# Two-layer graph network: the second graph product in panels of 512 columns, with the steps' weights made inside it, and six column sums moved from TensorE to VectorE

### What is the reference?

```python
# layer 0: x is (3327, 256), adj is (3327, 3327) and sparse
A = adj + I;  d = rowsum(A) ** -0.5
x = x + relu((d[:, None] * A * d[None, :]) @ (layernorm(x) @ W0.T))
scores = layernorm(x) @ Wg.T + bg            # 8 experts, the best two of each node, softmax of the two
x = x + sum_e combine_e * (relu(layernorm(x) @ W1[e].T + b1[e]) @ W2[e].T + b2[e])
# layer 1
z = layernorm(x) @ W.T + b                   # then standardised by column, ddof = 1
z = (z - z.mean(0)) / (z.std(0) + 1e-6)
x = x + (dinv[:, None] * A * dinv[None, :]) @ z
h = layernorm(x)
for _ in range(30):
    h = h + 0.01 * tanh(h);  h = h * sigmoid(h)
    h = layernorm(h) * ln_w + ln_b;  h = h @ W.T + b
x = x + h
```

### What does the change do?

**Six sums.** `PE_SUMS` goes from 13 to 7 chunks. Groups 4 and 5 (counted from 0) lose two each, groups 6 and 7 one each; VectorE adds these chunks. Groups 5, 6 and 7 then have no sum by TensorE, so their `rowsum` copy and the L911 matmuls fall away.

**The second product** is a new function in code without loops. Panels have 512 columns: 6 of them and a last one of 256. The matrix is laid out a second time on the host for it (`wide`, `narrow`). Chunks are 512 KB, in a ring of 10; the split tiles are 8. The identity is added to the raw adjacency on VectorE, 8 turns ahead, so that nothing is added at a panel's end. The column scale is no longer multiplied into z: variance, root and reciprocal are made during the first panel, and ScalarE multiplies when it copies a panel out of PSUM, where features are on partitions. z is scaled by dinv alone, on VectorE, two turns ahead.

**The weights of the steps** are loaded behind chunk 13 and made in turns 40 to 56 of the product. `steps_block` gets them ready.

```diff
-        PE_SUMS = (0, 0, 3, 3, 3, 2, 1, 1, 0)
+        PE_SUMS = (0, 0, 3, 3, 1, 0, 0, 0, 0)
...
+def second_graph_block(nc, g, wide, narrow, z, squares, weights, ffn):
...
+        WT = 4
+        WIDE = WT * P
+        PANELS = (NT + WT - 1) // WT
+        SPLITS = 8
+        RING = 10
...
+            for n in range(PANELS * CHUNKS):
+                p, c, r = n // CHUNKS, n % CHUNKS, n % RING
+                if n >= RING:
+                    sp.wait_ge(lo_done, (n - RING + 1) * CT)
+                if width(p) == WIDE:
+                    sp.dma_start(raw[:, r, :], wide[n * P:(n + 1) * P, :]).then_inc(loaded[r], 16)
...
+                if n == CHUNKS:
+                    sp.dma_start(wt[:], wt_in.rearrange("(k p) n -> p k n", p=P)).then_inc(w_loaded, 16)
...
+            def evict(p):
+                v = width(p)
+                act.wait_ge(mm_done, (p + 1) * NT)
+                if p == 0:
+                    act.wait_ge(rinv_done, 1)
+                else:
+                    act.wait_ge(tr_done, p)
                 for d in range(KD):
...
+            for m in range(END):
+                if m < TURNS:
+                    split_high(m)
+                if ended(m, 6) is not None:
+                    evict(ended(m, 6))
+                if ended(m, 17) is not None:
+                    normalise(ended(m, 17))
+                if m == 2 * NT:
+                    act.wait_ge(w2_done, KD)
+                    act.activation(w2h[:], w2[:], ACT.Copy).then_inc(w2h_done, 1)
...
+            def add_to_x(p):
+                dve.wait_ge(tr_done, p + 1)
+                for i, t in enumerate(tiles_of(p)):
+                    last = dve.scalar_tensor_tensor(out=g.x[:, t, :], in0=psT[:, i, :], scalar=g.dinv1[:, t:t + 1],
+                                                    in1=g.x[:, t, :], op0=ALU.mult, op1=ALU.add)
+                last.then_inc(x_done, 1)
...
+            for m in range(AHEAD):
+                if m in DIAGONAL:
+                    add_identity(m)
+            for m in range(END):
+                if m + AHEAD in DIAGONAL:
+                    add_identity(m + AHEAD)
+                if m < TURNS:
+                    split_low(m)
+                if m + 2 < NT:
+                    scale_z(m + 2)
+                    rest_of_z(m + 2)
+                if m == 12:
+                    variance()
+                if m == 16:
+                    column_scale()
+                if m == NT + 16:
+                    weights_first()
+                if m == NT + 22:
+                    weights_second()
+                if m == 2 * NT + 4:
+                    weights_rest()
+                if ended(m, 8) is not None:
+                    add_to_x(ended(m, 8))
...
+            for m in range(END):
+                if m < TURNS:
+                    contract(m)
+                if m == 6:
+                    squares_by_feature()
+                if m == NT + 14:
+                    weight_sums()
+                if ended(m, 3) is not None:
+                    turn_back(ended(m, 3))
...
-            pe.wait_ge(wprep, 2)
-            for k in range(KD):
-                pe.matmul(delta, lbm[:, k, :], wt[:, k, :], start=(k == 0), stop=False)
-            for k in range(KD):
-                pe.matmul(delta, g.negones[:], wlw[:, k, :], start=False, stop=False)
-            pe.matmul(delta, g.ones[0:1, :], bias[0:1, :], start=False, stop=True).then_inc(delta_done, 1)
-            pe.wait_ge(w_ready, 3 * KD)
```

More of the change, by code:

```diff
@@ new lines, in second_graph_block @@
+        lbm = sb("ffn_lbm", [P, KD, P])
+        w2, w2h, w2l = ffn
+        wt_in, lw_in, lb_in, b_in = weights
+        acc = [ps(f"g1_acc{b}", [P, KD, 512]) for b in range(2)]
+        psT = ps("g1_psT", [P, WT, D])
+        psV = ps("g1_psV", [P, 512])
+        psW = ps("g1_psW", [P, 512])
+        loaded = [sem(f"chunk{r}") for r in range(RING)]
+        sh_done, sl_done = sem("sh"), sem("sl")
+        diag_done, hi_done, lo_done, mm_done = sem("diag"), sem("hi"), sem("lo"), sem("mm")
+        evicted, tr_done, x_done = sem("evicted"), sem("tr"), sem("x")
@@ L1600, in _, with squares_by_feature, weight_sums @@
-            run(pe, panel, finish)
+            def squares_by_feature():
+                for d in range(KD):
+                    last = pe.matmul(psV[:, d:d + 1], squares[0:1, d * P:(d + 1) * P], g.ones[0:1, 0:1], start=True,
+                                     stop=True)
+                last.then_inc(psV_done, 1)
+            def weight_sums():
+                delta = psW[:, 0:D]
+                pe.wait_ge(lbm_done, 1)
+                for k in range(KD):
+                    pe.matmul(delta, lbm[:, k, :], wt[:, k, :], start=(k == 0), stop=False)
+                for k in range(KD):
+                    pe.matmul(delta, g.negones[:], wlw[:, k, :], start=False, stop=False)
+                pe.matmul(delta, g.ones[0:1, :], bias[0:1, :], start=False, stop=True).then_inc(delta_done, 1)
@@ L2144, in _, with steps_block @@
                 last.then_inc(var_mm, 1)
[L2146 to L2159 removed]
+def steps_block(nc, g, ffn, h0, out):
     with ExitStack() as ctx:
```

717 lines of the change are left out of this document (176 added, 541 removed).

### What did one profiled run look like?

The page is one execution under the profiler, slowest core; times in us unless marked ns, Lnnn a source line. Parts: engine busy times, 40 slices in busy tenths (PEclk is TensorE's granted clock), DMA queues, the critical chain, the costliest instruction groups (busy, mean ns, idle before and its releaser), DMA issues. The chain is left out here.

```text
span 1973.6 us, 43344 instructions
## 1 busy us (share of the span) xinstructions
PE 1823.2 (92%) x13038; PEld 1752.9 (89%) x13038; DVE 1623.5 (82%) x4238; ACT 1361.6 (69%) x2750; POOL 952.9 (48%) x1711
## 2 busy tenths in 40 slices
PE   6899999829999999778999969999999999999997
PEld 4689999829999999767999958999999999999997
DVE  5788778639999999647666649999999999999996
ACT  5334455426666666345566548999999999999995
POOL 2000134535555555440000007777777777777774
PEclk9899999959999999988999989999999999999999
DMA  8775678238888888425666500000000000000002
GB/s 306 227 259 169 208 208 184 86 131 227 237 232 227 239 232 230 102 78 194 190 185 184 149 6 2 1 2 2 2 1 2 2 2 2 1 2 1 2 2 70
DMA packets 100976, 226.22 MB, mean 115 GB/s; under 512 B 21313, under 2 KB 51779, under 8 KB 92364
## 3 DMA queue, kind: packets, MB, share of 16 engines
q1 hardware_dynamic: 86220, 206.33, 33.1%
q0 software_dynamic: 14592, 17.91, 4.8%
HBM read 204.43 MB, written 19.75 MB: 114 GB/s over the span
## 5 line engine op out<-in xcount | busy, mean ns | idle before, releaser
L2334 PE MATMUL ffn_psH<-ffn_w2h,ffn_vTh 128*128 128x256 f32 x1320 | 392.9, 298 | 1.7 <-DVE ffn_u L2408 1.7
L2334 PE MATMUL ffn_psH<-ffn_w2h,ffn_vTl 128*128 128x256 f32 x1320 | 374.0, 283 | 0.0
L2334 PE MATMUL ffn_psH<-ffn_w2l,ffn_vTh 128*128 128x256 f32 x1320 | 373.5, 283 | 0.0
L2441 POOL TENSOR_SCALAR ffn_vn<-ffn_vn,ffn_rstd,ffn_shift 128x256 f32<-128x256 f32 x540 | 299.9, 560 | 20.5 <-issue 0.9
L2396 DVE BATCH_NORM_STATS2 ffn_stats<-ffn_vn 128x6 f32<-128x256 f32 x780 | 284.8, 407 | 25.0 <-ACT ffn_vn L2364 23.6
L2408 DVE SCALAR_TENSOR_TENSOR ffn_u<-ffn_th,ffn_psH 128x512 f32<-128x512 f32 x390 | 263.7, 676 | 3.3 <-ACT ffn_th L2361 3.3
L2334 PEld LDWEIGHTS ffn_psH<-ffn_w2h,ffn_vTh 128*128 128x128 f32 x1320 | 252.8, 191 | 2.8 <-DVE ffn_u L2408 2.0
L2334 PEld LDWEIGHTS ffn_psH<-ffn_w2l,ffn_vTh 128*128 128x128 f32 x1320 | 253.2, 192 | 0.8
L2334 PEld LDWEIGHTS ffn_psH<-ffn_w2h,ffn_vTl 128*128 128x128 f32 x1320 | 252.4, 191 | 0.0
L2364 ACT ACTIVATE ffn_vn<-ffn_u 128x512 f32<-128x512 f32 x390 | 248.5, 637 | 0.8 <-DVE ffn_u L2408 0.8
L2361 ACT ACTIVATE ffn_th<-ffn_psH 128x512 f32<-128x512 f32 x390 | 232.8, 597 | 2.7 <-PE ffn_psH L2297 2.7
(11 more groups left out here) (244 smaller groups left out, 5160.2 us busy)
## 6 DMA issues: line engine op xcount, KB each, us to landing
g_raw<-in_adjt SPq DMA_DIRECT2D x272, 384.0 KB, 4.3
moe_w1raw<-in_wall SPq DMA_DIRECT2D x33, 1024.0 KB
moe_w2raw<-in_wall SPq DMA_DIRECT2D x33, 1024.0 KB, 5.9
g_raw<-in_adjl SPq DMA_DIRECT2D x27, 256.0 KB, 2.7
moe_b<-in_eb SPq DMA_DIRECT2D x33, 128.0 KB
xn_rows<-rt_hn SPq DMA_DIRECT2D x8, 384.0 KB, 4.2
x_rows<-x SPq DMA_DIRECT2D x8, 384.0 KB, 4.8
out<-ffn_vn SPq DMA_DIRECT2D x12, 256.0 KB
```

What stands on the lines that cost most here:

```text
L2334: last = pe.matmul(psH[w % R][:, q * D:(q + 1) * D], a[:, w % R, q * KD + k, :], b[:, k, :], start=(k == 0 and j == 0), stop=(k == KD - 1 ...
L2441: last = pool.tensor_scalar(vn[:, t, :], vn[:, t, :], rstd[:, s:s + 1], shift[:, s:s + 1], ALU.mult, ALU.add)
```

### What were the times without the change?

| | us |
|---|---|
| median of 3 runs | 1975.71 |
| the profiled execution | 1975.35 |
| its span | 1973.6 |
| first product, its first sweep | to 226 |
| experts, first to last matmul | from 433 |
| second product, first to last matmul | 909.16 to 1153.54 |
| steps, from their first matmul | 1173.73 |

### What happened to the run time?

Run time went down by 1.4%.

The changed kernel takes 1949.33 us in the median of four runs (1947.75 to 1949.87), the kernel before 1976.03 beside it (1974.92 to 1977.10): ratio 0.9864, 95% interval 0.9847 to 0.9881. The forecast was 1949.5. The span of the profiled execution is 1946.0 us, 27.6 less than before.

A forecast was written before the change was run, and what follows sets the result against it. TensorE, busy for 92% of the 1973.6 us span, was taken to bound the kernel. -10.0 - 3.8 + 1.6 - 1.8 - 1.5 - 10.4 = -25.9 us gave 1949.5 us (0.62, own range 1943 to 1956; 1939 to 1961 with rivals).

The forecast's parts named there:

- Six sums, -10.0: First sweep, last five groups: moving six sums to VectorE gains 10.0 us, between 16.6 gained and 5.7 lost.
- VectorE paces the fifth and sixth group: First sweep: VectorE sets the pace in the groups that got two additions each; no separate size given.
- No half clock behind the shortened degree stretches: First sweep: falls to half clock behind three shortened degree stretches vanish; 5.1 us counted if they go.
- these three are the ones that get shorter: First sweep: the three degree stretches followed by half clock lose their row sum matmuls, 3.7 us together.
- VectorE's additions setting the sweep: First sweep, sign of being wrong: VectorE's additions pace it; as rival VectorE paces, 1957.5 us, chance 0.17.
- The root, -3.8: Ahead of the second product: what lies between two copies moves into the first panel, 3.8 us gained.
- The start, +1.6: First DMA to first matmul of the second product: 6.0 us instead of 4.4, 1.6 lost (bounds 0.3 and 3).
- The product, -1.8: Second product with panels of 512 columns: 242.6 us against 244.4, at 226.7 ns a wide matmul.
- The rival of the shorter wide matmul: Second product: the wide matmul takes 215.5 ns, 10.5 us more gained, 1939 us; chance 0.10.
- The cover in the first panel: Second product, first panel: VectorE's 1.51 us a turn is even with TensorE; up to 2 us if it paces.
- The tail and the weights, -12.7 to the first matmul of the steps: Behind the second product: 1.5 us gained in the tail, and the 11.2 us of making the steps' weights go.
- The 0.8 us that I had expected back in the first steps: First steps: TensorE comes from 7 us of idle time and runs longer at 1.2 GHz, 0.8 us lost.

The follow-up runs named there:

- the old sums: Changed kernel with the old PE_SUMS, all six chunks back on TensorE, everything else new: 1961.33 us, ratio 0.9922; run once more unchanged: 1960.56 us.
- the spread old sums: Changed kernel with the old PE_SUMS and degree matmuls spread over items 2, 3 and 4 of the next group: 1955.49 us against 1960.56 in one piece.
- the changed kernel's repetition: The changed kernel run once more, unchanged, on the same chip as the run that cut six additions: 1949.34 us.
- the cut additions: Changed kernel with the six additions given to VectorE cut to 2 columns each, part of the degree sums left out: 1946.82 us against 1949.34.

### Why was the prediction right?

By its own steps:

- **Six sums, -10.0.** The five groups lost 10.9 us, 0.7 were lost ahead of them and 0.6 behind. Where they came from: the same groups without a fall, from the two profiles of the old sums (20.07, 21.90, 23.72, 26.84, 20.76), take 113.3 us, so the four half-clock stretches of the kernel before cost 6.2 (1.5 to 1.6 each; I had counted three at 1.7), and the work that left TensorE brought 4.7. I had priced that work at 11.5 (7.8 and 3.7); at full clock TensorE's busy time went from 109.2 us (the spread old sums) to 99.5 (the changed kernel's repetition), 9.7. Of these, VectorE's additions kept back 2.6, by the run that cut them. The other 2.4 stayed lost there too; part of that may be the half-clock stretch in the fifth group of that profile (TensorE busy for 18.55 us instead of 17.10), and no run separates it. The sum was right, its parts were less so: the clock gave more and the work less. And 10.0 came from no row; I took it between bounds of 16.6 gained and 5.7 lost. That it fell within 0.4 us of the profile is in part luck, the more so as the number of falls changes from one execution to the next.
- **VectorE paces the fifth and sixth group.** Shown by the cut additions, and it does so in the seventh as well. "VectorE's additions setting the sweep" was also on my list of signs of being wrong; it came true in three of the five groups and costs 2.6 us. The falls that remain in the sixth group are free, those in the fifth only when they come early.
- **No half clock behind the shortened degree stretches.** Right in all profiles. The step rested on "these three are the ones that get shorter"; the spread run backs it, since the same matmuls in pieces were not followed by a fall either. Why the clock falls behind some long stretches and not behind others stays open. The Trainium skill ("TensorE: Matmul & The Clock Gate", section "HAM oscillation — how this bites in real kernels") puts the oscillation of the clock down to TensorE's idle time. In the two groups above that is 0.9 us with a fall and 0.9 us without.
- **The root, -3.8:** -3.83.
- **The start, +1.6:** +1.81.
- **The product, -1.8:** -3.1, and -2.5 in the repeated profile (241.6 us). The term that was off is the start at half clock. With the variance's 0.3 us I carried over 4.0 us for it; the first panel takes 2.3 more than its 156 matmuls at 226.7 ns (35.4). Its half-clock stretch ended 3.1 us behind its first matmul, before the change 5.7 us behind. The pitch was exact: 226.7 ns. The rival of the shorter wide matmul is out by 11 ns a matmul. The Trainium skill ("TensorE: Matmul & The Clock Gate", section "Back-to-back issue gap") gives columns over 2.4 GHz and 2.5 ns, 216 ns, for it; this trace differs. The weights took 2.6 instead of 2.2.
- **The cover in the first panel** ("even with TensorE") held, with VectorE busy for 36.76 of 37.64 us, and it was closer than the forecast made it look: at 384 columns VectorE's work on the low parts of the sources costs the panel 3.3 us.
- **The tail and the weights, -12.7 to the first matmul of the steps:** -12.8. The 0.8 us that I had expected back in the first steps did not come (799.86 and 799.80).

The sum of the steps was 1.7 us short of the profile's 27.6: 1.3 in the product, 0.9 in the first steps and 0.1 in front of them, less 0.4 that the sums and 0.2 that the start fell short. The median moved by 26.7 us, the profiled execution was the fastest of its four.

### What carries over to other kernels?

Before moving work off the engine that paces, ask who paces next and through which waits, not only how busy it is: VectorE set a group here at 86%. Work taken off TensorE may pay twice, once by its own time and once by the clock (4.7 and 6.2 us here); read the granted clock behind each stretch of one-column matmuls and, where TensorE paces, spread them between full-width ones. And if a change moves scaling work to an engine and widens the panel in the same edit, price the narrow panel too: the wide panel may be what hides the added work.

### What did the runs show of the hardware?

- The pitch of these fp32r matmuls: 226.7 ns at 512 columns beside 173.3 at 384, the same 13.3 ns beside the columns (at 2.4 GHz) at both widths.
- The clock falls to 0.50 behind a degree stretch of 18 records (2.5 us) in one piece in some executions and not in others (13 cases of 21 in the sixth to ninth group, 0 of 27 behind stretches of 12 records), with TensorE idle for 0.9 us a group in both where it paces. A stretch of 3.4 us at half clock costs 1.56 us there. Where TensorE waits for VectorE it costs nothing if the wait comes after it (20.60 against 20.58 in the fifth group), and 0.9 us if it comes behind the wait.
- The third and fourth group of the first sweep took 34.84 to 38.03 us with a mean clock of 0.85 to 0.78, with the same instructions; for one program it was 34.86 and 38.03. Kernels that differ by 3 us as a whole are better told apart by stages.
- What was not settled: what decides whether the clock falls in a given execution; what sets the third and fourth group; and 1.9 us of the 7.75 by which the profiled run of the old sums beat its repetition.
